# Loads ordered by first use, a prologue in channel halves, and one attention tile taken into the last pair's end

### What is the reference?

```python
gate = jax.nn.sigmoid(x @ W2 + b2)
u = x @ W1 + b1
u = jax.nn.sigmoid(_causal_depthwise_conv(u, conv_w, conv_b))
xp = u @ x_proj_w
delta = jax.nn.softplus(xp[..., :DT_RANK] @ dt_proj_w + dt_proj_b)
dA = exp(delta * A);  dBu = delta * B * u            # B, C: columns of xp
h = dA_t * h + dBu_t;  y_t = sum_n(h * C_t)          # over 256 steps, 16 states
out = (y + u * D_skip) * gate @ Wo + bo              # then _layernorm(x + out)
# twice: x += local_attention(q, k, v) @ wo with q, k, v = shift_token(x) @ wqkv
#        (q, k l2-normalised and rotated), then x += (a * gelu(g)) @ w2 + b2
```

### Which lines change?

Loads are split by who needs them first: taps and W1 at the head of the sync queue, x and the identity and the small columns from ScalarE's queue, weights, then tables; the transformer's weights are issued only behind the first spread of C. TensorE runs ten matmuls on a constant before x. The sigmoid, softplus, delta and du of pair 0 are made in channel halves, delta and du of the first half on DVE; the copy of B's rows comes before the second half's exponential and logarithm. The 24 one-column matmuls that fold the norm's bias into the feed-forward bias move from the prologue to the seam. There, queries and keys of attention's tile 0 are made directly behind the last scan's sums, and rotated and squared before the last pair's norm is finished. The copy x0T is issued one tile later. Some on-chip buffers change places so that early attention tiles lie on ones no longer used.

```diff
+        taps_list = [(cwb, a["L0_attn_conv_w"].partition_broadcast(128)), (w1[:], a["L0_attn_W1"])]
+        x_list = [(xin[:], x_pairs[0]), (ident[:], a["c_ident"])]
+        bias_list = [
+            (cw[:], a["L0_attn_conv_w"].rearrange("(c p) k -> p c k", p=128)), (b1[:], a["L0_attn_b1"]), (cb[:], a["L0_attn_conv_b"]),
         ]
-        FIRST_LOADED = 16 * len(first_list)
-        load_list = [
...
+            (nA[:], a["L0_attn_A_log"].rearrange("(c p) k -> p c k", p=128)),
+            (bdt[:], a["L0_attn_dt_proj_b"]),
             (nb2[:], a["L0_attn_b2"]),
...
         ]
...
+        load_list = [
+            (wx[:], a["L0_attn_x_proj_w"].rearrange("(c p) n -> p c n", p=128)),
+            (onehot_src[:], a["c_onehot"]), (third[:], a["c_third"]),
+            (wdt[128 - RANK:128, :], a["L0_attn_dt_proj_w"]),
+            (wo[:], a["L0_attn_Wo"].rearrange("(c p) n -> p c n", p=128)),
+            (w2[:], a["L0_attn_W2"]),
...
+        table_list = [(maskf, a["c_mask"]), (rot_c[:], a["c_rot_c"]), (rot_s[:], a["c_rot_s"])]
...
-            for dst, src in first_list:
-                sp.dma_start(dst, src).then_inc(first_loaded, 16)
+            for dst, src in taps_list:
+                sp.dma_start(dst, src).then_inc(taps_loaded, 16)
             for dst, src in load_list:
                 sp.dma_start(dst, src).then_inc(weights, 16)
-            for dst, src in ffn_list:
-                sp.dma_start(dst, src).then_inc(ffn_loaded, 16)
+            for dst, src in table_list:
+                sp.dma_start(dst, src).then_inc(tables, 16)
...
             c_spread(0)
+            for dst, src in ffn_list:
+                sp.dma_start(dst, src).then_inc(ffn_loaded, 16)
...
-            sp.wait_ge(x_done, PAIRS)
+            sp.wait_ge(xt_ps, PAIRS)
...
-                if l > 0 and j == 0:
-                    sp.wait_ge(FF["x_updated"], PAIRS * l - PAIRS + n + 1)
+                if j == 0:
+                    if l > 0:
+                        sp.wait_ge(FF["x_updated"], PAIRS * l - PAIRS + n + 1)
+                    else:
+                        sp.wait_ge(x_done, n + 1)
...
-                    if t == -4 and l == 0:
+                    if t == -3 and l == 0:
+                        sp.wait_ge(x_done, PAIRS)
                         sp.dma_start(x0T[0:64], xT[0:64, :, 3:S + 3]).then_inc(x0_saved, 16)
...
-            pe.wait_ge(first_loaded, FIRST_LOADED)
             pe.wait_ge(consts_p, 1)
+            for k in range(10):
+                nc.tensor.matmul(pB[:, 0, 0, 0:128], ones_mean[:], ones_mean[:], start=True, stop=True)
+            pe.wait_ge(x_first, X_FIRST)
...
+                if below(n, 1) and part == 1:
+                    mm.then_inc(first_u, 1)
...
+                    if below(n, 1) and h == 0:
+                        mm.then_inc(first_dt, 1)
...
-                pe.wait_ge(b1_done, 1)
+                pe.wait_ge(bo_done, 1)
...
-            pe.wait_ge(taps_ready, 1)
             for part in range(2 * NH):
+                if part < 2:
+                    pe.wait_ge(taps_ready, 2 * part + 2)
                 u_rows(0, part)
             pe.wait_ge(weights, LOADED)
-            pe.wait_ge(consts_v, 1)
+            pe.wait_ge(wx_ready, 1)
             xp_rows(0)
             dt_rows(0)
-            pe.wait_ge(ffn_loaded, FFN_LOADED)
-
-            for l in range(DEPTH):
-                for c in range(2 * NC):
...
-                    mm = nc.tensor.matmul(pY[0:w, 0, k:k + 1], F[l]["w1"][:, c0:c0 + w], F[l]["lb"][:], start=True, stop=True)
-            mm = nc.tensor.matmul(pY[:, 0, 2 * NC * DEPTH:2 * NC * DEPTH + 1], less_mean[:], bo[:], start=True, stop=True)
-            mm.then_inc(b1_ps, 1)
-            b_rows(0, 0)
+            pe.wait_ge(columns, COLUMNS)
+            pe.wait_ge(wo_less, 1)
+            nc.tensor.matmul(pY[:, 0, 0:1], less_mean[:], bo[:], start=True, stop=True).then_inc(bo_ps, 1)
             pe.wait_ge(sp_a, 1)
             bT_rows(0)
+            b_rows(0, 0)
             turn_du(0, 0)
             pe.wait_ge(bT_copied, 1)
...
             pe.wait_ge(gate_e, PAIRS)
-            out_rows(PAIRS - 1)
-            variance_rows(PAIRS - 1)
-            pe.wait_ge(x_done, PAIRS)
-            pe.wait_ge(ffn_loaded, FFN_LOADED)
-            pe.wait_ge(tabs, 1)
...
+                def state_space_end():
+
+                    pe.wait_ge(ffn_loaded, FFN_LOADED)
+                    pe.wait_ge(scan, NQ * PAIRS)
+                    qk_rows(0, 0)
+                    out_rows(PAIRS - 1)
+                    for l in range(DEPTH):
+                        for c in range(2 * NC):
...
+                            mm = nc.tensor.matmul(pY[0:w, 0, k:k + 1], F[l]["w1"][:, c0:c0 + w], F[l]["lb"][:], start=True, stop=True)
+                    mm.then_inc(b1_ps, 1)
+                    variance_rows(PAIRS - 1)
+                    pe.wait_ge(x_done, PAIRS)
+                    pe.wait_ge(tabs, 1)
...
-                        if at(n):
+                        if at(n) and not (l == 0 and below(i, -1)):
...
+                if l == 0:
+                    state_space_end()
...
+            for dst, src in x_list:
+                act.dma_start(dst, src).then_inc(x_first, 16)
+            for dst, src in bias_list:
+                act.dma_start(dst, src).then_inc(biases, 16)
+            for dst, src in column_list:
+                act.dma_start(dst, src).then_inc(columns, 16)
             nc.scalar.preload_act_table_set("natural_log_exp_and_others")
             act.wait_ge(consts_p, 1)
-            act.wait_ge(first_loaded, FIRST_LOADED)
...
             x_copy(0)
-            act.wait_ge(weights, LOADED)
+            act.wait_ge(columns, COLUMNS)
             nc.scalar.activation(nA[:], nA[:], ACT.Exp).then_inc(a_exp, 1)
-            u_sigmoid(0, True)
+            act.wait_ge(first_conv, 1)
+            nc.scalar.activation(usg[:, 0, :], pW[:, 0, :], ACT.Exp, scale=-1.0, bias=nub[:, 0:1]).then_inc(first_sig, 1)
+            act.wait_ge(first_sig, 1)
+            nc.scalar.activation(usg[:, 0, :], usg[:, 0, :], ACT.Ln, bias=one[:]).then_inc(first_sig, 1)
+            act.wait_ge(first_sig, 2)
+            nc.scalar.activation(u[:, 0].rearrange("p s t -> p (s t)"), usg[:, 0, :], ACT.Exp, scale=-1.0)
+            act.wait_ge(u_conv, 1)
+            nc.scalar.activation(usg[:, 1, :], pW[:, 1, :], ACT.Exp, scale=-1.0, bias=nub[:, 1:2]).then_inc(sig_e, 1)
+            act.wait_ge(sig_e, 1)
...
+            act.wait_ge(sig_l, 1)
+            nc.scalar.activation(u[:, 1].rearrange("p s t -> p (s t)"), usg[:, 1, :], ACT.Exp, scale=-1.0).then_inc(u_sig, 1)
+            xp_copy(0, True)
+            act.wait_ge(u_sig, 1)
+            act.wait_ge(first_dt, 1)
+            nc.scalar.activation(sp_m[:, 0, :], pW[:, 0, :], ACT.Relu, bias=bdt[:, 0:1])
+            nc.scalar.activation(sp_l[:, 0, :], pW[:, 0, :], ACT.Abs, bias=bdt[:, 0:1]).then_inc(first_exp, 1)
+            act.wait_ge(first_exp, 1)
...
+            act.wait_ge(first_exp, 2)
...
+            act.wait_ge(dt_ps, 1)
+            nc.scalar.activation(sp_m[:, 1, :], pW[:, 1, :], ACT.Relu, bias=bdt[:, 1:2])
+            nc.scalar.activation(sp_l[:, 1, :], pW[:, 1, :], ACT.Abs, bias=bdt[:, 1:2]).then_inc(sp_a, 1)
             act.wait_ge(consts_v, 1)
-            xp_copy(0, True)
-            softplus(0, True)
+            decay(0, 0)
             bT_copy(0)
-            for q in range(4):
+            act.wait_ge(sp_a, 1)
+            nc.scalar.activation(sp_l[:, 1, :], sp_l[:, 1, :], ACT.Exp, scale=-1.0).then_inc(sp_e, 1)
+            act.wait_ge(sp_e, 1)
+            nc.scalar.activation(sp_l[:, 1, :], sp_l[:, 1, :], ACT.Ln, bias=one[:]).then_inc(sp_done, 1)
+            for q in range(1, 4):
                 decay(0, q)
             pairs(act, step)
             square(PAIRS - 1)
-            rsqrt(PAIRS - 1)
-
-            act.wait_ge(x_done, PAIRS)
-            act.wait_ge(ffn_loaded, FFN_LOADED)
...
+                if l == 0:
+                    square(0)
+                    rsqrt(PAIRS - 1)
+                    act.wait_ge(x_done, PAIRS)
...
+            def first_taps(h):
+
+                p = pW[:, h, :].rearrange("p (s t) -> p s t", s=2)[:, :, 0:3]
+                return nc.vector.tensor_tensor(p, p, early[:, h, :].unsqueeze(1).to_broadcast([128, 2, 3]), ALU.subtract)
...
-            dve.wait_ge(first_loaded, FIRST_LOADED)
-            dve.wait_ge(consts_p, 1)
+            dve.wait_ge(taps_loaded, TAPS)
             for k in range(4):
-                mm = nc.vector.tensor_tensor(w1k[:, k, :], w1[:], cwb[:, :, k], ALU.mult)
-            mm.then_inc(taps_ready, 1)
+                nc.vector.tensor_tensor(w1k[:, k, :], w1[:], cwb[:, :, k], ALU.mult).then_inc(taps_ready, 1)
+            dve.wait_ge(biases, BIASES)
...
-            dve.wait_ge(taps_ready, 2)
-            early_taps(0)
             dve.wait_ge(weights, LOADED)
```

(183 more changed lines are left out.)

### Where does the old version spend its time?

How to read it: one execution, slowest core, us unless ns; L and a number is a source line. 1 busy time by engine, 2 the same in 40 slices (tenths; PEclk the granted TensorE clock), 3 DMA queues, 4 the chain that set the end, 5 groups by cost and what they waited for, 6 DMA issues and landing times. The chain is left out here.

```text
span 1231.0 us, 23191 instructions
## 1 busy us (share of the span) xinstructions
PE 1128.8 (92%) x8019; PEld 628.6 (51%) x8110; DVE 932.5 (76%) x982; ACT 903.4 (73%) x2164; POOL 952.6 (77%) x507
## 2 busy tenths in 40 slices
PE   5899999999999785899999997997899999997995
PEld 2444545545454432566666665332556666665442
DVE  3799999999999983878878884345778888775255
ACT  1988898898988831778888887422678888888443
POOL 1799999999999972999999995001999999996601
PEclk8899999999999896999999999998999999999998
DMA  5431412213132103111100100000111101100002
GB/s 177 145 104 44 145 52 94 103 43 126 54 104 86 52 0 79 29 26 25 26 21 19 26 21 10 9 0 2 27 27 25 26 17 24 26 21 10 1 1 68
DMA packets 41722, 58.27 MB, mean 47 GB/s; under 512 B 7386, under 2 KB 28612, under 8 KB 41668
## 3 DMA queue, kind: packets, MB, share of 16 engines
q1 hardware_dynamic: 41668, 57.57, 15.7%
HBM read 40.51 MB, written 2.36 MB: 35 GB/s over the span
## 5 line engine op out<-in xcount | busy, mean ns | idle before, releaser
L1230 DVE TENSOR_TENSOR_SCAN hb<-dA,pB 128x1024 f32<-128x1024 f32 x128 | 290.6, 2282 | 11.8 <-PE pB L530 6.5
L1557 POOL TENSOR_TENSOR hb<-hb,csb 128x1024 f32<-128x1024 f32 x104 | 244.2, 2362 | 16.0 <-DVE hb L1230 15.9
L1590 POOL TENSOR_TENSOR qk<-t 128x1024 f32<-128x1024 f32 x64 | 151.4, 2365 | 115.0 <-DVE t L1353 115.0
L549 PE MATMUL pY<-hb,ident 128*128 128x512 f32 x464 | 222.0, 597 | 4.2 <-POOL hb L1555 4.1
L1108 ACT ACTIVATE P<-P,rn 128x128 f32<-128x128 f32 x512 | 198.0, 391 | 0.0
L1597 POOL TENSOR_TENSOR rn<-floored,minus_half 128x16 f32<-128x16 f32 x64 | 190.6, 2978 | 0.0
L935 ACT ACTIVATE dA<-delta,nA 128x510 f32<-128x510 f32 x256 | 164.3, 708 | 24.0 <-DVE hb L1230 20.7
L1610 POOL TENSOR_TENSOR P<-P,rs 128x1024 f32<-128x1024 f32 x64 | 121.4, 1897 | 32.1 <-DVE rs L1380 32.1
L685 PE MATMUL pA<-wqkv,hT 128*128 128x512 f32 x256 | 128.0, 624 | 18.4 <-ACT qk_sq L1081 11.9
L549 PEld LDWEIGHTS pY<-hb,ident 128*128 128x128 f32 x464 | 84.5, 191 | 82.5 <-issue 69.8
L1350 DVE TENSOR_TENSOR t<-pA,tc 128x1024 f32<-128x1024 f32 x64 | 78.1, 1221 | 50.2 <-PE pA L685 50.1
(11 more groups left out here) (167 smaller groups left out, 2472.5 us busy)
## 6 DMA issues: line engine op xcount, KB each, us to landing
csb<-c_rows SPq DMA_DIRECT2D x64, 512.0 KB, 3.8
Vm<-V SPq DMA_DIRECT2D x64, 128.0 KB, 2.3
hT<-xT SPq DMA_DIRECT2D x64, 64.0 KB, 1.8
xin<-in_L_attn_x SPq DMA_DIRECT2D x8, 256.0 KB, 4.3
x0T<-xT SPq DMA_DIRECT2D x2, 1024.0 KB, 11.5
out<-rows SPq DMA_DIRECT2D x8, 256.0 KB, 3.6
wqkv<-in_L_ffn_wqkv SPq DMA_DIRECT2D x2, 768.0 KB
w1f<-in_L_ffn_w SPq DMA_DIRECT2D x2, 341.0 KB
```

What stands on the lines that cost most here:

```text
L549: mm = nc.tensor.matmul(pY[:, q // NG, :], ident[:], hb[HB[q]][:, k, :], start=False, stop=(q % NG == NG - 1 and k == states - 1), skip_gr ...
L1230: nc.vector.tensor_tensor_scan(hb[HB[q]][:].rearrange("p k t -> p (k t)"), dA[q % NDA][:].rearrange("p k s t -> p (k s t)"), pB[:, q % 2]. ...
L1557: nc.gpsimd.tensor_tensor(state[:], state[:], csb[:, q % NG], ALU.mult).then_inc(hc_done, 1)
L1590: nc.gpsimd.tensor_tensor(qk[j][:], t1[j % 2][:], t2[j % 2][:], ALU.add).then_inc(A["qk_rotated"], 1)
```

### How long did it take before?

| What | Value |
|---|---|
| Median of three runs | 1232.02 us (1230.98 to 1232.39) |
| Profiled execution: time; span of its trace | 1232.75 us; 1231.0 us |
| PE busy | 1128.8 us (92%) |
| DVE, POOL, ACT busy | 932.5 us (76%), 952.6 us (77%), 903.4 us (73%) |
| Mean granted TensorE clock | 0.971 of full speed |
| First scan starts | 40.68 us |
| Last scan ends; x of the last pair is finished | 456.06 us; 471.86 us |

### What happened to the run time?

Change in run time: -1.2%.

The changed kernel took 1217.1 us (median of four runs, 1216.18 to 1218.09), the kernel before, in the same runs, 1232.2 us: a ratio of 0.9879 with a 95% interval of 0.9862 to 0.9896. The forecast was 1215.5 us with a range of 1208 to 1223. The two profiled spans differ by 16.6 us (1231.0 and 1214.4), and that difference is taken apart here by milestones of the two timelines.

The account below looks back on a forecast made before the run. The prediction took a serial chain, with nothing throughput-bound, to set the time in the prologue and at the seam. From 1232.0 us it took 10 for the prologue and 6.5 for the seam: 1215.5 us, range 1208 to 1223.

Parts of the forecast that it names:

- The prologue up to the first scan: Ahead of the first scan: xp 4 to 6 us sooner, injection wait shorter; together 8 to 11 us, say 10.
- What the chain loses should come off the end nearly one for one: Prologue and seam: a steady pipeline follows each, so time cut from the serial chain shortens the whole nearly equally.
- Softplus, delta and du in halves: Prologue, xp's copy to first injection: about 7 us instead of 11.35, with half 0's delta and du on DVE.
- The seam: Last scan to attention's tile 1: tile 0's work moves into waits, removing the 9.55 us wait; net 5 to 8, say 6.5.
- two deductions: Seam: tile 0's matmuls delay the output projection 1 to 3 us; bias matmuls outlast the squares by about 1.4.
- Loads by need: Prologue start: loads in order of need let the tap matmuls, starting at 9.71 us, begin 1.5 to 2 us sooner.
- The matmuls ahead of x: Prologue: filler matmuls before x may save 1 to 2 us of the tap matmuls' 9.93 us.
- The strongest way to the other side: Transformer weights share transfer engines with C's spread, GpSimd waits, prologue gain spent, seam gain cancelled: 1234 us; slower: 0.02.

### Why was the prediction right, and where it was not?

The time came out near the forecast, 15.1 us lower where 16.5 were predicted. The main cause is that attention's first tile was taken out of the serial chain between the last pair and the rest of attention: the second tile starts 0.06 us behind the finished x, where it had started 9.55 us behind it. The shortened prologue gives nearly all the rest. The profiled spans differ by 16.6 us: 6.5 of them stand by the fourth scan, 0.2 come up to the last, 9.8 come between the last scan and the second attention tile, and 0.2 behind it. With tile 0 put back behind the last pair's norm and all else kept, the kernel took 1228.33 us instead of 1217.1, so its new place is the larger part. But the prediction had its parts the other way about, 10 us for the prologue and 6.5 for the seam. The one came out 3.5 us too high and the other 3.3 too low; that these two errors nearly cancel in the sum is luck.

**The prologue up to the first scan: the size right, with help from a term that was not in the sum.** Forecast were 8 to 11 us; the first scan starts 10.56 us sooner. Ahead of the copy of xp are 5.50 us of it: 0.96 from the taps' start (1.5 to 2 had been expected), 1.18 from their duration, 1.51 from the sigmoid in halves, and 1.85 in the projection of xp, whose matmuls took 1.96 us instead of 3.75, at a granted clock of 1.00 instead of 0.50. TensorE had waited 2.49 us ahead of them, and 4.00 in the kernel before; but in one other profile with the same wait of 2.49 us they took 3.59, so this gain doesn't come in each execution. From that copy to the first scan it is 8.14 us instead of 13.20. Counted from the copy's end to the first injection (the product of du and B that the scan takes in) it is 6.30 us, where 11.35 had been and 7 were forecast. Here the clock helped too. With softplus over both halves as in the kernel before, softplus began 2.75 us behind the start of xp's copy instead of 4.46, as the matmuls ahead of it took 1.98 us instead of 3.78, and from there to the first injection both took the same (7.48 and 7.47 us). So by this estimate some 3.5 of the 10.56 us are clock, which the forecast had in no term; without them it would be 7.0, below the 8 of its range.

**"What the chain loses should come off the end nearly one for one": the step that failed.** The first scan is not where the steady pipeline begins. The fourth is: its input comes from TensorE, which turns products made on ScalarE, behind the next pair's taps. Of 10.56 us it got 6.48. The 4.1 us went in three pieces, read from the two traces. TensorE's turning of the second half of du waits for ScalarE's copy of the first, which stands behind the decays: the lead counted from xp's copy shrinks from 5.06 to 3.15 us, 1.9 lost. Turning du and spreading B then took 1.09 and 1.06 us instead of 0.63 and 0.59, 0.8 lost. The next pair's taps took 4.94 us instead of 3.60, 1.3 lost. The last two are clock: TensorE had been busy 0.01 of the 3.5 us ahead, the granted clock was 0.50 (1.2 GHz) there and 0.53 in the 4.8 us behind, where before it had been 1.00. With ScalarE's copy of du put ahead of three decays, the second half was turned 1.4 us sooner, the fourth scan came 0.7 us sooner, and the kernel took 1214.88 us, not to be told from 1217.1 by its spread of 1213.80 to 1218.69. With seven matmuls on a constant in the gap, which filled 1.73 us of it and left 2.86 empty, the fourth scan came 0.5 us sooner; a longer fill was not tried.

**Softplus, delta and du in halves: right in mechanism, worth nothing in time.** With softplus over both halves at once and delta and du back on GpSimd the first scan came 3.4 us later behind xp's copy, but the fourth 0.7 us sooner, and the kernel took 1214.16 us, less than the change. In that kernel TensorE waited 1.42 us for the copy of du instead of 3.54, with 2.8 us of work shortly ahead of that wait, the clock was back at 1.00 when the taps began, and they took 3.60 us. What the prologue keeps behind xp's copy, 1.0 us, is hence no work of the halves; the matmuls of delta at full clock (1.98 instead of 3.78 us) are enough for it. The cause for the lower median is shown only in part: 1.9 of the 3.1 us between the two profiled spans lie ahead of xp's copy, where the kernels are the same.

**The seam: right in mechanism, mis-sized by its two deductions.** The wait of 9.55 us between the finished x and tile 1 shrank to 0.06, as forecast. Against that the prediction set 1 to 3 us by which tile 0's matmuls would delay the last pair's output projection, and 1.4 for the 24 bias matmuls; these terms leave 5.2 to 7.2 us, where it said 5 to 8, and 9.8 were measured. The bias matmuls cost 0.85 us (the squares were done at 460.08, TensorE went on at 460.93). In the prologue they had cost nothing that shows: the 7.48 us told above are without them, the 7.47 with them. But tile 0's matmuls delayed nothing: the projection began 0.7 us later and ended 1.0 us sooner, counted from the last scan's end, since its six matmuls ran at full clock, in 2.7 us instead of 4.5. Shown apart: with tile 0 put back behind the norm, x was finished 17.22 us behind the last scan; with four matmuls of the same size there whose result is read by nobody, 15.53 us, exactly as in the change, with the granted clock at 1.00 instead of 0.65. Of these 1.7 us the projection's end has 1.2 and the norm's two matmuls behind it, 1.10 us instead of 1.59, have 0.5; the latter had been at full clock in the kernel before (1.12 us). So the work moved into the gap paid 1.7 us for its place, on top of the chain of 9.85 us that it took out. By the Trainium skill, "TensorE: Matmul & The Clock Gate", Part 1, a monitor sets this clock by how busy TensorE has been of late; the trace agrees, with a clock of 1.00 behind the fed gap and 0.65 behind the empty one.

**Loads by need: the taps began 0.96 us sooner, not 1.5 to 2.** The last of the loads that the taps need released VectorE at 7.02 us, where the whole first list had done so at 7.44. The rest of the 0.96 us comes from the taps waiting no longer for all four products of taps and W1 (9.65 us in the kernel before) but for the copy of x (8.61 us). W1 was issued at 1.20 us instead of 1.78, but the loads of W1 and W2 took 5.5 us to land, by the median, where they had taken 2.5. The Trainium skill, "DMA: Bandwidth & Descriptors", section "Issuing engines are not separate DMA queues", says that transfers issued from several engines run on the same 16 DMA engines and save only the time of issuing; that agrees with these numbers, though no run here varied the lists alone.

**The matmuls ahead of x: not settled.** Forecast 1 to 2 us. Without them the kernel took 1217.86 us, with them 1217.1, and the ranges overlap (1217.14 to 1218.84 and 1216.18 to 1218.09). The 16 tap matmuls took 8.88 us without them, and from 7.11 to 9.74 us in six profiles with them.

**The strongest way to the other side did not come.** It had the transformer's weights hold up the loads of C, and 1234 us. They did share the transfer engines: traffic was 389 GB/s from 31.4 to 34.9 us and still 355 from 41 to 45, where the kernel before, whose last load of weights was issued at 22.92 us, had 382 from 37 to 41 us and 3 from 44 to 47. But the rows of C's products name VectorE's scan as what they waited for, not a load.

### What carries over to other kernels?

Measure a shortened prologue at the first point where all engines depend on each other, not at the first instruction of the main engine: here it led by 10.56 us at the first scan and by 6.48 at the fourth, and splitting the softplus into halves gained 3.4 us at the one and lost 0.7 at the other. When independent work can be moved into a gap of TensorE ahead of a chain of its matmuls, the deduction for the delay may have the wrong sign, since the chain then runs at full clock: four matmuls of 1.88 us in the gap made x ready 1.7 us sooner. And a copy that another engine waits for should not stand in a queue behind work that nobody needs yet.

### What did the runs show of the hardware?

Kernels that are the same up to the copy of xp differ there by up to 5.1 us from one profile to the next; as each kernel was profiled once, its own part in this isn't told apart from that of the execution. The tap matmuls took 7.11, 8.55, 8.75 or 9.74 us, with the projection of xp behind them at 1.95 or 1.96 us in five profiles and 3.59 in the slowest, and the copy of xp started between 20.07 and 25.14 us. That scatter is larger than most of the parts tried here, so sizes were read from the traces, counted from xp's copy or from the last scan's end.

The three profiles with 7.11 us are those in which TensorE waited least between the ten matmuls on a constant and x, 0.48 to 0.62 us; with waits of 0.69, 1.23 and 1.49 us the taps took 9.74, 8.75 and 8.55. No run sets this wait by itself, so a cause isn't shown.

The granted clock of a short window near the start doesn't always match the pace: from 9.0 to 11.0 us the kernel without the first matmuls has 1.00 on record, while its tap weight loads followed each other every 0.86 us, as they do elsewhere at a granted clock of 0.50, against 0.43 later in the same row of matmuls.
